# Four of the eight closing additions of the routed results moved from VectorE to GpSimd

### What does this kernel compute?

```python
x = x + tanh(g_xattn) * cross_attention(layernorm(x), ctx)      # 64 x 64 tokens, width 128
h = layernorm(x)
w, idx = top_2(softmax(h @ Wg)); w = w / (sum(w) + 1e-9)        # 8 experts
y_e = silu(h @ W1[e] + b1[e]) @ W2[e] + b2[e]
shared = silu(h @ Ws1 + bs1) @ Ws2 + bs2
x = x + tanh(g_ffn) * (w[0] * y_idx0 + w[1] * y_idx1 + 0.1 * shared)
```

### What was edited?

For the groups 0, 2, 4 and 6, GpSimd makes the wide addition, with a semaphore of its own, `o_pool`; VectorE makes it for 1, 3, 5 and 7, and leaves `combine` after the multiply-adds of the others. SyncE waits, in the same order of groups, for whichever semaphore belongs to the group. GpSimd takes its four additions after its last scatter.

```diff
-        o_w = sem("o_w")
+        o_w, o_pool = sem("o_w"), sem("o_pool")
...
+        POOL_GROUPS = (0, 2, 4, 6)
...
             for g in range(GROUPS):
-                sp.wait_ge(o_b, g + 1)
+                if g in POOL_GROUPS:
+                    sp.wait_ge(o_pool, POOL_GROUPS.index(g) + 1)
+                else:
+                    sp.wait_ge(o_b, g - len([p for p in POOL_GROUPS if p < g]) + 1)
                 sp.dma_start(out[:, GT * g:GT * (g + 1), :], x_res[:, GT * g:GT * (g + 1), :]).then_inc(o_stored, 16)
...
+            for g in POOL_GROUPS:
+                gp_.wait_ge(o_a, GT * g + GT)
+                gp_.wait_ge(o_w, GT * g + GT)
+                nc.gpsimd.tensor_tensor(x_res[:, GT * g:GT * g + GT, :], x_res[:, GT * g:GT * g + GT, :], y_in[g][:, :, 1, :],
+                                        ALU.add).then_inc(o_pool, 1)
...
+                if g in POOL_GROUPS:
+                    return
                 ve.wait_ge(o_a, GT * g + GT)
                 ve.wait_ge(o_w, GT * g + GT)
                 nc.vector.tensor_tensor(x_res[:, GT * g:GT * g + GT, :], x_res[:, GT * g:GT * g + GT, :], y_in[g][:, :, 1, :],
```

### Where does the old version spend its time?

How to read it: one execution, slowest core, us unless ns; L and a number is a source line. 1 busy time by engine, 2 the same in 40 slices (tenths; PEclk the granted TensorE clock), 3 DMA queues, 4 the chain that set the end, 5 groups by cost and what they waited for, 6 DMA issues and landing times.

```text
span 630.5 us, 21062 instructions
## 1 busy us (share of the span) xinstructions
PE 581.3 (92%) x7675; PEld 520.2 (83%) x7675; DVE 450.6 (71%) x1048; ACT 449.9 (71%) x991; POOL 358.7 (57%) x709
## 2 busy tenths in 40 slices
PE   6989999999999999999999998898489999999994
PEld 5868888888888888788888787787489999999883
DVE  4688898888989888888888888434545545444637
ACT  3779999999898888889889787462245454554665
POOL 2545567765666677667767757556305555555310
PEclk9899999999999999999999999797699999999997
DMA  7900100120100100100200000011222222221156
GB/s 226 325 11 2 36 19 3 35 78 3 54 3 27 44 28 20 60 11 16 66 11 15 16 11 19 18 37 47 75 57 77 73 73 78 74 81 57 51 187 227
DMA packets 22500, 37.07 MB, mean 59 GB/s; under 512 B 5136, under 2 KB 13072, under 8 KB 22272
## 3 DMA queue, kind: packets, MB, share of 16 engines
q1 hardware_dynamic: 17792, 26.81, 13.8%
q0 software_dynamic: 4320, 8.92, 4.0%
q10 hardware_dynamic: 288, 0.00, 0.0%
HBM read 22.71 MB, written 13.01 MB: 57 GB/s over the span
## 4 chain that ended last, share of the span: by engine, by line
PE 81%; issue 5%; ACT 4%; DVE 4%; POOL 2%; DMA 2%; another core or an unknown queue 1%; DVEq 0%; ACTq 0%; POOLq 0%; SPq 0%
PE ps L1599 10%; PE ps L1401 9%; PE ps L1345 8%; PE ps L1313 8%; PE ps L1315 7%; PE ps L1314 6%; PE ps L1371 6%; PE ps L1386 5%; PE ps L1354 4%; PE ps L1482 4%; PE ps L1583 3%; PE ps L1585 3%; PE ps L1584 3%; PE ps L1571 1%; DMA gates<-in_g_ffn 1%
## 5 line engine op out<-in xcount | busy, mean ns | idle before, releaser
L763 POOL DMA_INDIRECT results<-spo,xs_ix x71 | 69.1, 974 | 86.6 <-DVE spo L1269 74.9
L439 ACT ACTIVATE qk_T<-ps,lnw 128x512 f32<-128x512 f32 x128 | 96.8, 786 | 8.0 <-PE ps L1345 7.4
L846 DVE TENSOR_REDUCE ss<-wide 128x16 f32<-128x1024 f32 x64 | 77.8, 1216 | 20.6 <-ACT wide L415 19.2
L853 DVE TENSOR_TENSOR wide<-ps,rstd 128x512 f32<-128x512 f32 x128 | 87.3, 682 | 5.3 <-POOL rstd L678 5.0
L1313 PE MATMUL ps<-w_hi,xc_hi 128*128 128x512 f32 x192 | 87.5, 456 | 3.7 <-DVE w_lo L783 2.8
L1345 PE MATMUL ps<-ident,wide 128*128 128x128 f32 x512 | 77.7, 277 | 1.1 <-DVE wide L853 0.9
L415 ACT ACTIVATE wide<-ps 128x512 f32<-128x512 f32 x128 | 76.0, 595 | 2.1 <-PE ps L1315 2.1
L1315 PE MATMUL ps<-w_hi,xc_lo 128*128 128x512 f32 x192 | 76.5, 399 | 0.0
L1314 PE MATMUL ps<-w_lo,xc_hi 128*128 128x512 f32 x192 | 75.8, 395 | 0.0
L704 POOL DMA_INDIRECT routed<-rows_all,slot x64 | 64.3, 1005 | 19.2 <-issue 16.4
L572 ACT ACTIVATE qk_T<-ps,b_now 128x256 f32<-128x256 f32 (+1 forms) x160 | 59.6, 455 | 20.0 <-remote 10.5
(11 more groups left out here) (202 smaller groups left out, 1391.4 us busy)
## 6 DMA issues: line engine op xcount, KB each, us to landing
v_sb<-routed SPq DMA_DIRECT2D x31, 130.0 KB
xc_in<-in_x SPq DMA_DIRECT2D x8, 256.0 KB, 3.0
xc_in<-in_ctx SPq DMA_DIRECT2D x8, 256.0 KB, 3.4
w_raw<-in_L_ffn_W SPq DMA_DIRECT2D x8, 256.0 KB, 2.6
out_x<-x_res SPq DMA_DIRECT2D x8, 256.0 KB, 2.4
x_res<-in_x SPq DMA_DIRECT2D x1, 1792.0 KB, 8.6
w_raw<-results SPq DMA_DIRECT2D x3, 512.0 KB, 4.7
rows_all<-results SPq DMA_DIRECT2D x3, 512.0 KB, 8.8
```

The source lines that it names most:

```text
L439: nc.scalar.activation(qk_T[:, n, 4 * j:4 * j + 4, :].rearrange("p a n -> p (a n)"), ps[6 + j][:, :], ACT.Identity, bias=lnw[:, 2 * n + 1: ...
L763: gp_.indirect_dma_start(out=results[:, :], out_offset=bass.IndirectOffsetOnAxis(ap=xs_ix[:, b4, a:a + 1], axis=0), in_=yb[:, b4, a, :], i ...
L846: nc.vector.tensor_reduce(ss[:, n, :], sq[:, n, :].rearrange("p (h d) -> p h d", h=HEADS), AX.X, ALU.add).then_inc(ss_ready[n], 1)
L853: nc.vector.tensor_tensor(qk_n[:, n, j * 512:(j + 1) * 512].rearrange("p (h d) -> p h d", h=8), ps[2 * n + j][:, :].rearrange("p (h d) -> ...
```

### What were the times without the change?

| | before |
|---|---|
| median of 3 runs | 631.6 us (631.44 to 631.77) |
| profiled execution, its own time | 632.31 us |
| its span | 630.5 us |
| TensorE busy | 581.3 us (92%) |
| VectorE busy | 450.6 us (71%) |
| ScalarE busy | 449.9 us (71%) |
| GpSimd busy | 358.7 us (57%) |

### Did it help?

New time over old: 1.0039, so close to no change.

| | before | after |
|---|---|---|
| median, all runs | 630.51 us (626.06 to 632.98, 42 runs) | 633.21 us (628.78 to 636.9, 42 runs) |
| ratio | | 1.0039, 95% interval 1.0025 to 1.0053 |
| span of the profiled execution | 630.5 us | 631.1 us |

The change makes the kernel 0.39% slower, about 2.5 us by the ratio (the two medians lie 2.7 us apart). Single runs of either kernel spread over 7 to 8 us, and the same instruction of the closing stage comes a few microseconds earlier or later in one profiled execution than in another. From there to the end of the span I call the tail. Before, it ran from 621.17 to 630.5: 9.3 us.

The account below looks back on a forecast made before the run. The prediction took VectorE, then group 7's store, to bound the kernel's last 12 us. A gain of 1.18 us less 0.1 us of store overlap gave 1.1 us, so 630.5 us, range 630.1 to 631.5.

Parts of the forecast that it names:

- the term of 1.18 us to be gained on VectorE: Closing stage: without the additions of groups 4 and 6, VectorE's last addition ends near 626.9 instead of 628.06 us.
- The two additions that mattered: Wide additions of groups 4 and 6 leaving VectorE after TensorE's end: 0.57 us and 0.61 us saved.
- GpSimd's addition: Group 6's wide addition on idle GpSimd, from about 625.0 to 626.4 us; nearest two-input operation on 128x512 took 1,308 ns.
- The additions of groups 0 and 2: Moving them off VectorE brings nothing, since VectorE waits for TensorE later, before the step at 617.6 us.
- The stores of groups 6 and 7: At the end, issued about 0.5 us apart instead of 1.8, each about 0.6 us of transfer; overlap costs about 0.1 us.
- The prediction's way to slower: GpSimd and VectorE slow each other; group 6's addition takes three times 1.3 us, delaying group 7's store: 632.8 us; slower 0.09.
- a milder form: Same mutual slowing, but group 6's addition ready at 627.4 us: only 0.3 us of gain left, 631.3 us.

### Why was the prediction wrong?

The prediction was 1.1 us less (630.5 us, counted from the 631.6 us of three runs; 0.17%, within what counts as no change). Measured were about 2.5 us more: ratio 1.0039, with 633.21 us against 630.51 us. Two things failed in it: a cost that it put at nothing without a reason, GpSimd's leaving, which alone makes the outcome, and the term of 1.18 us to be gained on VectorE.

**The main cause: GpSimd became the last engine to leave, and leaving took it 5.9 us.** The prediction ended the kernel with the store of the last group, 2.4 us after VectorE's last addition. It took GpSimd for an idle engine, whose work costs nothing if it is done in time for its store. But the closing signals of all engines stand together at the end of the span, and GpSimd's queue closes with a drain (its last row, behind which it signals) that ended 5.94 us after its last instruction. Before, that instruction was a scatter over at about 605 us, and the drain ended at 611 us, unseen. The change puts the end of the last instruction at 624.93 us, so the drain ends at 630.87 us and the span at 631.1, while SyncE has all stores landed at 628.4 and waits 2.5 us. From the end of TensorE's last matmuls to the end it is 11.65 us instead of 9.3.

The runs show this cause from both sides. With one addition of the four on GpSimd, that of group 6, the stretch after TensorE was 11.9 us and the ratio 1.0038, the whole loss. With the three others there and group 6's back on VectorE it was 9.0 us in the trace, with the drain over 1.3 us before the last store had landed (ratio 1.0017, interval 0.9991 to 1.0043, too wide to add to that). And the kernel before, its additions all on VectorE, became 0.59% slower (interval 0.35% to 0.82%) by one fill of 0.10 us on GpSimd after the last addition: its drain ended 5.8 us after the fill, and the stretch was 13.2 us.

**The second term: the 1.18 us to be saved on VectorE were given back.** The two additions that mattered do leave VectorE, as the prediction said. But a GpSimd addition, which reads two tiles of SBUF (the on-chip memory that holds the tiles), holds up VectorE's multiply-adds, which read two tiles there as well. The balance is read from one start to the next, in the stretch from TensorE's end to the last addition. In the kernel before, VectorE's rows for the groups 5 and 6 are:

```profile
622.64 1.14 DVE L1276 SCALAR_TENSOR_TENSOR x_res<-rows_all,wtok,x_res 128x128 f32<-128x128 f32 x4
623.82 0.69 DVE L1280 TENSOR_TENSOR x_res<-x_res,rows_all 128x512 f32<-128x512 f32 x1
624.43 1.13 DVE L1276 SCALAR_TENSOR_TENSOR x_res<-rows_all,wtok,x_res 128x128 f32<-128x128 f32 x4
```

The step behind group 4's addition starts 0.05 us after TensorE instead of 0.69, so 0.64 us is saved (the prediction said 0.57), and 0.61 us for group 6's addition: 1.25 us. Group 5's four multiply-adds take 1.53 us to the next start instead of 1.18, 0.35 lost. The eight of groups 6 and 7 take 3.22 us, where the same two groups took 1.16 + 1.17 = 2.33 without company, 0.89 lost. That is 1.24 us lost against 1.25 saved, and VectorE's last addition ends 6.88 us after TensorE instead of 6.89. In the kernel after, narrow windows show where the 0.89 us lie, in one multiply-add beside its neighbour:

```profile
623.47 0.34 DVE L1286 SCALAR_TENSOR_TENSOR x_res<-rows_all,wtok,x_res 128x128 f32<-128x128 f32 x1
...
623.73 1.35 DVE L1286 SCALAR_TENSOR_TENSOR x_res<-rows_all,wtok,x_res 128x128 f32<-128x128 f32 x1
```

The second of them starts just after GpSimd's addition of 623.63 to 624.93 us began and ends 0.15 us after it ended, at 625.08, where its neighbour took 0.34 us. Group 5's first multiply-add, which met group 4's addition 0.55 us before that one's end, took 0.71 us and ended 0.16 us after it: they are held until GpSimd is done, not slowed throughout. The Trainium skill says so in SBUF — State Buffer, section "Who interferes with whom": a VectorE instruction with two inputs in SBUF and a GpSimd instruction that reads SBUF contend for one read port, the later of the two waits for the whole of the earlier, and a GpSimd instruction that only writes is no party to it. By that rule, the traces agree: with an unused GpSimd addition of other tiles beside four multiply-adds these took 2.20 us instead of 1.13, with a fill of the same size in its place 1.13 us. VectorE's step of the shared expert, which reads one tile of SBUF and one of PSUM (where TensorE leaves its results), was not held: it started at 619.50 us beside GpSimd's addition of 619.57 to 620.83 and kept its 0.75 us.

**What held.** GpSimd's addition was priced at 1.31 us from a row of another line and took 1.26 to 1.30 us. The additions of groups 0 and 2 brought nothing, as expected; group 0's even held up four multiply-adds (1.94 us instead of 1.13), and VectorE's wait for TensorE (1.27 us before the step at 615.92 us) took that in. The stores of groups 6 and 7 did not hinder one another: all had landed 2.1 us after VectorE's last addition, 2.0 before.

**How the risk was told.** The prediction's way to slower named the two engines hindering each other and let the harm reach the end through a GpSimd addition three times as long and the order of the stores. That addition kept its length; it was VectorE that was held up, and by itself this only cancelled the gain. Nor do the figures it gave for this, an end 1.2 us later or, in a milder form, a gain of 0.3 us left, follow from its own terms: a last store issued 0.84 us later with up to 0.6 us of transfer in front of it gives up to 1.4 us, and one issued 0.66 us earlier with the same in front leaves 0.1 us. The way that came true, the closing drain, was in neither the sum nor the risks, though the kernel before had its row: a drain of 7,072 ns from 603.9 us in the rows of the program's closing line. The page's busy shares and groups do not list it, and the chain of work that ended last, taken from the kernel after, stops at VectorE's last addition.

**What stays open.** Why the drain is so long was not tried. It follows a two-input addition, a scatter and a fill of one column by nearly the same 5.8 to 5.9 us, so of these it does not depend on which one was last; whether a program without GpSimd's own transfers has it too, no run here shows. That GpSimd's reading is what holds VectorE rests on one trace with an addition and one with a fill, which differ in length too (1.29 and 0.53 us). Whether the variant with group 6 back on VectorE is faster than the kernel before by its 0.3 us is below what the timed runs tell (ratio 1.0017, interval 0.9991 to 1.0043).

### What carries over to other kernels?

Ask of work that is moved to another engine not only how long it takes there, but when that engine can leave the program: take the last instruction of each engine, add its drain, and compare the sum with the landing of the last store. Here GpSimd had to be done 5.9 us before the last store had landed, which left it the additions up to group 4 and not group 6's. And a GpSimd addition that reads SBUF was not beside VectorE's two-input work but in its way: one of 1.3 us cost VectorE up to 1.1 us, while it took 0.61 us of work off it. What it costs depends on what it meets: group 6's cost 0.89 us for 0.61, group 4's, which ran in part beside the step that reads PSUM, 0.35 us for 0.64.

### What did the runs show of the hardware?

- GpSimd's closing drain ended 5.8 to 5.9 us after its last instruction in all seven kernels here, whatever that was: a scatter of 0.96 us, additions of 1.27 to 1.30 us, a fill of 0.10 us, a fill of 0.53 us (drain row of 6.4 us from the fill's start). The same rows of TensorE, ScalarE and VectorE ended within 0.1 us of their engine's last instruction, in both the kernel before and the one after; VectorE's is 0.73 us long and begins with its last addition of 0.69 us.
- A multiply-add of VectorE with two SBUF inputs, 0.34 us alone, took 1.35 and 1.41 us when it met a GpSimd addition that had started 0.10 and 0.03 us before it, and ended 0.15 us after it each time. The GpSimd addition kept its 1.3 us. Beside a GpSimd fill of 0.53 us four multiply-adds kept their 1.13 us.
- A wait at the end of the program can carry the wrong name: in the kernel after, 2.5 us were put down to TensorE's queue, where GpSimd's was the one that came late.
